# A blocked gated-attention/MoE kernel: where the token list is built inside the last shared MLP

## The diff under test

The 4 groups of one-hots are written beside chunks 1 and 2 (two each) in place of chunks 1 to 4 (one each), and TensorE's products with them stand after down of chunks 1 and 2. The list is copied out at chunk 4 in place of chunk 6. GpSimd's loads of the pieces that share the one-hots' buffer wait for the products and not for that copy. The splits of the 19 pieces beside the chunks are spread anew. In the last MLP the two slots of the down weights are swapped, so that its first down load can be issued one chunk of the sequence before earlier.

```diff
--- before.py
+++ after.py
@@ -94,7 +94,7 @@
 
 def down_slot(b, c):
 
-    return DOWN_SLOT[c] if b < B - 1 else c % 2
+    return DOWN_SLOT[c] if b < B - 1 else (c + 1) % 2
 
 
 def down_fills(b, c):
@@ -327,7 +327,7 @@
 
 
         ahead_pieces = 5
-        beside_chunk = [1, 1, 1, 1, 1, 2, 3, 3, 3, 2, 1]
+        beside_chunk = [1, 0, 0, 2, 3, 3, 3, 3, 2, 2, 0]
         split_by = [ahead_pieces + sum(beside_chunk[:c + 1]) for c in range(CH)]
         assert split_by[-1] == PIECES
 
@@ -518,8 +518,9 @@
                 scanning(bb)
                 between(bb)
             b = B - 1
+            sp.wait_ge(s["down_done"], CH * b - 1)
+            load_down(b, 0)
             sp.wait_ge(s["down_done"], CH * b)
-            load_down(b, 0)
             load_down(b, 1)
             store_x16(b)
             for c in range(CH):
@@ -686,7 +687,7 @@
                 if c == 0:
                     pe.wait_ge(s["yg"], ET * min(b + 2, B))
                     after(pe, s["fin_ok"], b)
-                hi, lo = (hall[:, 0, c, :], hall[:, 1, c, :]) if beside else (hhi[:, slot, :], hlo[:, slot, :])
+                hi, lo = (hall[:, 0, c, :], hall[:, 1, c, :]) if beside else (hhi[:, c % 2, :], hlo[:, c % 2, :])
                 for m in range(ET):
                     for n, (low, lhs) in enumerate(((0, hi), (1, hi), (0, lo))):
                         last = pe.matmul(acc[:, m, :], lhs[:, P * m:P * (m + 1)], down_tile(slot, low),
@@ -778,8 +779,9 @@
                     if c + 1 < CH and c >= 1:
                         up_of(c + 1)
                     down(b, c)
-                    if 1 <= c <= 2 * TT // GROUP:
-                        list_group(c - 1)
+                    if c in (1, 2):
+                        list_group(2 * c - 2)
+                        list_group(2 * c - 1)
 
             def turn_x(i, slot, listed, first=False):
                 pe.wait_ge(list_in[slot], 16 * listed)
@@ -1613,11 +1615,12 @@
             for c in range(CH):
                 if c >= 2:
                     chunk(c)
-                if 1 <= c <= 2 * TT // GROUP:
-                    place_tokens(c - 1)
+                if c in (1, 2):
+                    place_tokens(2 * c - 2)
+                    place_tokens(2 * c - 1)
                 if c == 6:
                     sort_choices()
-                if c == 2 * TT // GROUP + 2:
+                if c == 4:
                     ve.wait_ge(s["list_ps"], 2 * TT // GROUP)
                     ve.tensor_copy(listed[:], ps[1][:, 0:NT]).then_inc(s["listed_ok"], 1)
                 for j in range(split_by[c] - beside_chunk[c], split_by[c]):
@@ -1699,7 +1702,7 @@
                 if j == 3 * 6:
                     pool.wait_ge(s["base_out"], 16 * ET * (B - 1))
                 if j == 3 * 7:
-                    pool.wait_ge(s["listed_ok"], 1)
+                    pool.wait_ge(s["list_ps"], 2 * TT // GROUP)
                 if j == PIECES - 1:
                     pool.wait_ge(s["experts_lo"], j - 1)
                 pool.dma_start(raw, src).then_inc(early_in[j // 3], 16)
```

## The computation

```python
shared = jnp.einsum('ti,hi->th', jax.nn.silu(x @ sh_gate_w.T) * (x @ sh_up_w.T), sh_down_w)
logits = x @ router_weight.T
...
top_v, top_i = jax.lax.top_k(probs, TOP_K)
...
for e in range(E):
    gu = x @ gate_up_proj[e].T
    gate, up = (gu[:, :I_MOE], gu[:, I_MOE:])
    cur = jax.nn.silu(gate) * up @ down_proj[e].T
    out = out + cur * combine[:, e:e + 1]
out = out + jax.nn.sigmoid(x @ shared_gate_w.T) * shared
```

## The kernel as it stood

| | before |
|---|---|
| median of 3 runs | 1185.25 us (1183.78 to 1187.6) |
| the profiled execution: its own time | 1184.97 us |
| its span | 1183.0 us |
| PE / DVE / ACT / POOL busy | 86% / 70% / 52% / 43% |
| chain of waits, share on PE | 63% |
| mean granted TensorE clock | 0.918 |

### One profiled run, no edit

The page is one execution under the profiler, slowest core; times in us unless marked ns, Lnnn a source line. Parts: engine busy times, 40 slices in busy tenths (PEclk is TensorE's granted clock), DMA queues, the critical chain, the costliest instruction groups (busy, mean ns, idle before and its releaser), DMA issues.

```text
span 1183.0 us, 14072 instructions
## 1 busy us (share of the span) xinstructions
PE 1013.5 (86%) x4508; PEld 499.5 (42%) x4509; DVE 834.0 (70%) x1112; ACT 613.6 (52%) x868; POOL 513.6 (43%) x268
## 2 busy tenths in 40 slices
PE   5466667799999999999999998888998999999960
PEld 1121122444444444444444443443445666666630
DVE  5899998889998779998689999317673222222253
ACT  3654435678764657674748766423363334334320
POOL 0366660477890357893147887101011111111255
PEclk8688888599999799999899999979999999999995
DMA  5455431353331354332335442429444222222358
GB/s 179 144 204 204 166 122 68 119 180 121 131 111 63 118 196 143 134 124 81 109 108 186 136 140 100 176 102 391 157 173 145 83 89 80 80 89 82 99 183 284
DMA packets 56513, 165.55 MB, mean 140 GB/s; under 512 B 7617, under 2 KB 8129, under 8 KB 55441
## 3 DMA queue, kind: packets, MB, share of 16 engines
q1 hardware_dynamic: 48192, 132.96, 32.2%
q0 software_dynamic: 8272, 31.99, 8.3%
HBM read 134.26 MB, written 36.96 MB: 145 GB/s over the span
## 4 chain that ended last, share of the span: by engine, by line
PE 63%; DVE 18%; issue 7%; ACT 6%; DMA 3%; POOL 2%; DVEq 0%; POOLq 0%; SPq 0%; ACTq 0%
PE ps_gu L670 13%; PE acc L802 12%; PE acc L611 11%; PE acc L692 8%; PE ps_gu L827 6%; DVE land L1285 5%; DVE land L1274 4%; PE ps L632 2%; PE ps_gu L580 2%; DVE land L1295 2%; DVE land L1199 2%; DVE w L1295 2%; POOL land L1746 2%; PE ps L790 1%; ACT L1010 1%
## 5 line engine op out<-in xcount | busy, mean ns | idle before, releaser
L1672 POOL TENSOR_TENSOR land<-land 128x1024 f32<-128x1024 f32 x124 | 372.2, 3008 | 209.3 <-DVE land L1259 99.0
L670 PE MATMUL ps_gu<-xh,wup 128*128 128x512 f16 x704 | 219.7, 382 | 16.6 <-ACT mbuf L1010 11.6
L1285 DVE TENSOR_TENSOR_SCAN land<-ps,land 128x512 f32<-128x512 f32 x192 | 223.4, 1203 | 0.4
L611 PE MATMUL acc<-w,ident 128*128 128x512 f32 x384 | 185.3, 606 | 8.6 <-DVE w L1295 8.6
L968 ACT ACTIVATE ps<-land,amat 128x512 f32<-128x512 f32 x192 | 129.7, 688 | 109.1 <-DVE land L1285 108.7
L802 PE MATMUL acc<-land,wup 128*128 x936 | 153.9, 315 | 0.0
L670 PE MATMUL ps_gu<-xl,wup 128*128 128x512 f16 x352 | 134.3, 382 | 0.0
L1295 DVE TENSOR_TENSOR w<-land 128x1024 f32<-128x1024 f32 x96 | 129.6, 1350 | 4.2 <-PE acc L611 2.8
L611 PE MATMUL acc<-land,ident 128*128 128x512 f32 x128 | 80.2, 766 | 60.7 <-DVE land L1295 60.6
L1731 POOL DMA_INDIRECT xst<-x_dram,listed x39 | 38.7, 993 | 199.1 <-PE ps L790 198.5
L670 PEld LDWEIGHTS ps_gu<-xh,wup 128*128 128x128 f16 x704 | 69.1, 98 | 122.4 <-issue 49.0
(11 more groups left out here) (197 smaller groups left out, 1530.7 us busy)
## 6 DMA issues: line engine op xcount, KB each, us to landing
land<-bc_dram SPq DMA_DIRECT2D x32, 1024.0 KB, 5.4
wup<-up_split SPq DMA_DIRECT2D x44, 512.0 KB, 3.3
y_dram<-wdown SPq DMA_DIRECT2D x39, 256.0 KB, 2.0
w<-w_raw SPq DMA_DIRECT2D x11, 768.0 KB, 5.2
wdown<-down_split SPq DMA_DIRECT2D x32, 256.0 KB, 2.7
land<-x_up POOLq DMA_DIRECT2D x10, 704.0 KB, 8.0
y_dram<-w_raw SPq DMA_DIRECT2D x24, 256.0 KB, 3.8
up_split<-wup SPq DMA_DIRECT2D x11, 512.0 KB, 2.7
```

Of the source, the lines that this page charges most:

```text
L611: last = pe.matmul(acc[:, e, :], ident[:], slots[:, e % 2, n, :], start=False, stop=(n == 1 and u >= SL - ET), skip_group_check=True)
L670: last = pe.matmul(bank[:], wup[:, slot, at:at + P], rhs[:, k, :], start=(n == 0), stop=(n == UPS // 2 - 1), skip_group_check=True)
L1285: ve.tensor_tensor_scan(st[:, e % 2, n, :], ps[n], dbu[:, e % 2, n, :], 0.0, ALU.mult, ALU.add).then_inc(s["scan_n"], 1)
L1672: pool.tensor_tensor(dbu[:, e % 2, :, :], du[:, e:e + 1, :].broadcast_to([P, 2, L]), bc[:, t % 2, 0:2, :], ALU.mult).then_inc(s["dbu_ready ...
```

## On the chip

Change in run time: +0.51%.

The changed kernel took 1195.19 us (median of 11 runs, 1185.55 to 1200.58), the kernel before 1187.55 us beside it (11 runs, 1178.91 to 1191.20). The ratio is 1.0051, with a 95% interval of 1.0031 to 1.0072: slower by half a per cent.

What follows compares the result with a forecast made beforehand. TensorE was taken to set the end of the last MLP, with only chunk 2's load stall able to move. The sum was minus 0.65 to minus 2.5 us, likeliest minus 1.2, giving 1184.0 us; range 1181.3 to 1187.3 us.

Steps and rivals of the forecast that it cites:

- run beside it and are not waited for: Last MLP: list, token gather and piece splits run beside TensorE's path, so spreading the splits anew removes nothing from it.
- the rival: Last MLP: idle time splits in two, each followed by lowered clock, 1.85 us a chunk; VectorE delays chunk 2; 1189 us, chance 0.1.
- the longer one-hot block: Beside chunk 2: two groups hold VectorE 6.2 us from 817.3; free unless loads come over 3 us earlier.
- The gain from the swapped down slots: Chunk 2's up load: one 256 KB down load leaves the crowded DMA engines, saving 0.65 us, perhaps 2 us.
- the earlier list: Last MLP: building the list some 17 us sooner removes nothing from TensorE's path.
- the product order: Last MLP, TensorE: the 32 list products stay, and a group costs 0.20 us wherever it stands.

## Looking back

### Why the prediction was wrong

**The measured outcome and its main cause.** The kernel became slower by 0.5% (1195.19 us beside 1187.55 us), because of how the splits of the experts' raw weights were spread anew over the chunks (`beside_chunk`). The raw weights are 24 pieces, numbers 0 to 23 and three to an expert; ScalarE makes the high part of a piece and VectorE then its low part. The new spread puts the boundary between two experts inside chunks 4 to 8, behind the first piece of each. There ScalarE must wait for VectorE, since the next expert's weights overwrite the last one's raw pieces: 1.89 us of idle time on ScalarE and then 1.50 us on VectorE, as the pair was seen in chunk 5, so that a chunk took VectorE 9.1 us where TensorE needs 7.8. The new spread also puts the last piece, number 23, into chunk 9 in place of 10. Its load needs the buffer of piece 21 and went out 84.53 us after the first up matmul, much as before (84.00), but the piece was now wanted a chunk sooner, and ScalarE waited 2.49 us for it. ScalarE and VectorE lagged behind by then, so that TensorE had no work left to cover this wait. It held back chunk 10's hidden values, TensorE idled 3.52 us and did its last 12 down matmuls at a granted clock of 0.50, in 5.07 us where 2.59 are usual. With the splits changed to whole experts per chunk and all else of the change kept, the last MLP took 92.72 us in place of 100.08, and the kernel was at 0.9999 (0.9971 to 1.0027) of the kernel before. Neither part is the cause by itself: with the last piece put back to chunk 10 and the boundaries left inside the chunks the last MLP took 94.77 us. With whole experts up to chunk 6 and the last chunks left as they were, the load went out at 79.97 us and ScalarE waited 2.37 us for it, but TensorE still had work, lost 0.13 us, and the last MLP took 93.09 us.

**The step that failed.** The prediction said that the splits "run beside it and are not waited for", so that spreading them anew "removes nothing from the path". It removes nothing, but it can add, and I never priced that. VectorE's work beside a chunk fits into TensorE's 7.8 us: three splits, one gated product (it gives the chunk's hidden values) and one low part took 7.4 us with whole experts. What does not fit are the waits between ScalarE and VectorE inside a chunk. They could be read from the wait in `split_piece` and the piece numbers of each chunk, and none was in the kernel before: from 840 us on ScalarE had 0.0 us of idle time in front of its 12 splits of raw pieces that lie in the weights' space, where the changed kernel had 8.2 us in front of 13. A row with no wait says that the order is right, not that order is indifferent. The kernel before with the new splits alone and nothing else changed showed this step by itself: 1.0101 (1.0046 to 1.0155).

**The range and the rival.** The prediction gave 1181.3 to 1187.3 us, and its way to a slower kernel was two idle times with a lowered clock behind each, and chunk 2's hidden values held back by the longer one-hot block. The idle time and the lowered clock came, but the clock fell at the last chunk, and the cause was the splits. VectorE wrote its two groups of one-hots in 6.2 us, and they did hold chunk 2's hidden values: these started at 825.72 us, straight behind the one-hots and 1.1 us after the chunk's up matmuls ended at 824.60. It cost nothing, as TensorE came to those values only at 833.58 us, behind chunk 3's up matmuls. So that a slower kernel was named at all (1189 us, a chance of 0.1) is luck: the place and the reason were wrong, and 3.75 us over the 1185.25 of then is short of the 6 us that a ratio of 1.0051 means.

**The gain from the swapped down slots.** The prediction said minus 0.65 to minus 2.5 us, likeliest minus 1.2, because 256 KB leave the crowded loads. It was not there to leave. In the kernel before, that down load was issued at 797.86 us and had landed 2.6 us later, and the other one by 804.0 us; the load of chunk 2's up weights, which should gain, was issued at 805.37 us. From 797.8 to 800.5 us the DMA engines' share was 0.62, from 800.5 us on 1.01. With the slots swapped the up load took 11.6 to 12.05 us from issue to landing in five executions (11.68 before), and chunk 2's up matmuls began 17.00 to 17.47 us after the first one (17.09 before). So this term is nil.

In the changed kernel's trace chunk 3's up matmuls do start 0.94 us sooner (25.98 against 26.92 us after the first). That is luck with the clock in this one execution: chunk 2's 24 up matmuls ran at the full one, in 5.35 us, though TensorE had stood idle for 3.77 us in front of them. The same stretch of the span before and after (length, busy us and instructions of PE, PEld, DVE, ACT and POOL, then the granted clock, 0.76 and 1.00, DMA share, GB/s):

```profile
817.00:824.00 7.00, 6.91 (x25) 2.83 (x26) 5.01 (x18) 1.97 (x2) 0.00 (x0) 0.76 1.02 415
```

```profile
817.00:824.00 7.00, 4.75 (x22) 2.15 (x23) 6.32 (x26) 1.43 (x2) 0.00 (x0) 1.00 1.02 415
```

In the four other kernels with the same slots these matmuls took 7.0 us at a granted clock of 0.76, as in the kernel before, and chunk 3 began at 27.41, 27.62, 27.06 and 27.50 us (0.2 us of this is the second list group that now stands ahead).

With the harmful splits gone, the change measures 0.9999 (whole experts per chunk), 1.0021 (the old splits) and 1.0005 (whole experts up to chunk 6), all with intervals that hold 1. The part of the forecast that called the earlier list, the product order and the slots worth nothing clear of noise was right.

### What to carry to other kernels

Where two engines work through a list of pieces in turn, look at which piece each group begins with, not only at how many it holds: a buffer shared between neighbouring units makes some pieces wait for the other engine, and a group that straddles this boundary pays a full round trip. Before one moves side work that "has slack", the slack should be priced with its waits, and summed over all chunks, as lag that is hidden in each chunk can surface at the last one. When two small waits are in question, the four cases (neither, one, other, both) are worth their runs: here the wait for the last piece's load cost 0.37 us by itself and the waits at expert boundaries 2.05 us, and together they cost 7.36 us. And before a load is said to leave a crowd, its landing should be compared with the time at which the crowd begins.

### What the runs showed of the hardware

Issuing a 256 KB load some 10 us sooner did not bring the next 512 KB load forward: it took 11.6 to 12.05 us from issue to landing, against 11.68. The order of times explains this, as the moved load had landed at 800.5 us and the next one was issued at 805.37; no run tested it by itself. The up load after that took 14.0 to 15.3 us in four of the five executions with the early load and 16.9 in the fifth, against 16.1 and 16.3 in the two without; whether the early load did that was not tested.

Idle time at the end of the stage was dearer than its length: 3.52 us of waiting brought another 2.48 us by the lowered clock, while 0.13 us in the same place brought none. The length of the idle time does not settle it: in the changed kernel 3.77 us in front of chunk 2 were followed by matmuls at a granted clock of 1.00, while in the six other profiled executions 3.6 to 4.2 us in the same place were followed by 0.76, which made 24 matmuls take 7.0 us in place of 5.35.
